# One transfer per batch for the context, key weights issued by ScalarE, and POOL's weight splits behind the normalised rows

**Profile.** How to read it: one execution, slowest core, us unless ns; L and a number is a source line. 1 busy time by engine, 2 the same in 40 slices (tenths; PEclk the granted TensorE clock), 3 DMA queues, 4 the chain that set the end, 5 groups by cost and what they waited for, 6 DMA issues and landing times.

```text
span 196.6 us, 3027 instructions; the slowest of 8 cores (194.4 to 196.6 us)
## 1 busy us (share of the span) xinstructions
PE 183.1 (93%) x1124; PEld 146.9 (75%) x1124; DVE 104.6 (53%) x239; ACT 89.2 (45%) x195; POOL 51.6 (26%) x64
## 2 busy tenths in 40 slices
PE   6149996999999999999999999999999999999993
PEld 6038884985777777778667787388898899898882
DVE  0489897599788777645855554221523311311321
ACT  3134899965798667564565654131111111112110
POOL 1166345861586412222333420003000000000000
PEclk9856999999999999999999999999999999999999
DMA  2689260019201910000000000999940000000001
GB/s 71 165 239 325 63 202 0 2 15 344 92 3 37 359 59 0 3 0 0 0 3 0 2 5 0 262 269 343 328 153 0 3 0 0 0 0 3 0 0 47
DMA packets 10378, 16.68 MB, mean 85 GB/s; under 512 B 1230, under 2 KB 8316, under 8 KB 10364
## 3 DMA queue, kind: packets, MB, share of 16 engines
q1 hardware_dynamic: 10364, 16.49, 27.0%
HBM read 16.26 MB, written 0.23 MB: 84 GB/s over the span
## 4 chain that ended last, share of the span: by engine, by line
PE 79%; ACT 8%; DVE 7%; DMA 3%; issue 1%; SPq 0%
PE bank L648 19%; PE bank L667 13%; PE bank L514 7%; PE bank L488 7%; PE bank L389 6%; ACT keys L728 5%; PE bank L343 5%; PE bank L470 4%; PE bank L612 4%; PE bank L345 3%; PE bank L344 3%; DMA ctx_raw<-in_ctx 3%; PE bank L473 3%; DVE q_l L947 3%; PE bank L398 2%; DVE rows L902 2%
## 5 line engine op out<-in xcount | busy, mean ns | idle before, releaser
L648 PE MATMUL bank<-xnT,raw 128*128 128x224 f32 (+1 forms) x188 | 40.2, 355 | 0.0
L648 PEld LDWEIGHTS bank<-xnT,raw 128*128 128x128 f32 (+1 forms) x188 | 34.9, 189 | 2.8 <-issue 1.4
L1163 DVE TENSOR_TENSOR h<-bank,sl 128x224 f32<-128x224 f32 (+1 forms) x26 | 10.2, 392 | 44.2 <-PE bank L648 36.0
L1234 POOL TENSOR_SCALAR prob<-prob,rinv 112x487 f32<-112x487 f32 x32 | 22.0, 700 | 44.6 <-DVE rinv L975 44.6
L854 ACT ACTIVATE sl<-bank 128x224 f32<-128x224 f32 (+1 forms) x26 | 9.3, 356 | 49.5 <-PE bank L648 49.5
L667 PE MATMUL bank<-raw,h 128*112 128x256 f32 (+1 forms) x120 | 30.4, 382 | 0.0
L757 ACT ACTIVATE prob<-bank,nmax 112x487 f32<-112x487 f32 x32 | 21.0, 663 | 18.3 <-DVE nmax L968 18.3
L667 PEld LDWEIGHTS bank<-raw,h 128*112 128x112 f32 (+1 forms) x120 | 20.8, 176 | 4.5 <-issue 1.5
L968 DVE TENSOR_REDUCE nmax<-bank 112x1 f32<-112x487 f32 x32 | 19.7, 659 | 5.1 <-PE bank L473 5.0
L938 DVE TENSOR_TENSOR keys<-bank,keys 64x488 fp32r<-64x488 f32 x32 | 21.2, 664 | 1.8 <-ACT keys L728 1.2
L728 ACT ACTIVATE keys<-bank 64x488 fp32r<-64x488 f32 x32 | 18.3, 570 | 4.1 <-PE bank L398 3.5
(11 more groups left out here) (113 smaller groups left out, 265.7 us busy)
## 6 DMA issues: line engine op xcount, KB each, us to landing
raw<-in_gate_upT SPq DMA_DIRECT2D x5, 1392.0 KB, 8.6
raw<-in_downT SPq DMA_DIRECT2D x5, 640.0 KB, 9.9
raw<-in_wkv SPq DMA_DIRECT2D x4, 256.0 KB, 6.9
wq<-in_wq SPq DMA_DIRECT2D x1, 1024.0 KB, 8.2
raw<-in_wkv SPq DMA_DIRECT2D x2, 512.0 KB, 9.6
raw<-in_wo SPq DMA_DIRECT2D x1, 1024.0 KB, 7.3
ctx_raw<-in_ctx SPq DMA_DIRECT2D x6, 125.0 KB
raw<-in_downT SPq DMA_DIRECT2D x10, 64.0 KB, 10.5
```

The costliest lines, as they stand in the source:

```text
L648: mm = pe.matmul(to[n % 2][0:width, 0:N], w[:, c * GU + at:c * GU + at + width], xnT[:, c, :], start=(c == 0), stop=(c == C - 1))
L1234: pool.tensor_scalar(prob[:, n % 4, 0:SK], prob[:, n % 4, 0:SK], rinv[:, n:n + 1], 1.0, ALU.mult, ALU.mult).then_inc(normed, 1)
```

**Starting point.**

| what | value |
|---|---|
| time, median of 3 runs | 218.77 us (217.46 to 224.73) |
| the profiled execution's own time | 198.36 us |
| span of its slowest core (core 3) | 196.6 us |
| PE busy | 183.1 us (93%) |
| DVE busy | 104.6 us (53%) |
| ACT busy | 89.2 us (45%) |
| POOL busy | 51.6 us (26%) |
| mean granted clock, die 0 and die 1 | 0.979, 0.989 |

**Computes.**

```python
def _layernorm(x, w, b):
    m = jnp.mean(x, axis=-1, keepdims=True)
    v = jnp.mean(jnp.square(x - m), axis=-1, keepdims=True)
    return (x - m) * jax.lax.rsqrt(v + EPS) * w + b

def xattn(x, latents, Wq, Wkv, Wo, ...):     # x: context (B, 375, 256); latents: (B, 112, 256)
    xn = _layernorm(x, ln1_w, ln1_b)
    ln = _layernorm(latents, ln2_w, ln2_b)
    q = ln @ Wq                                # Wq: 256 x 1024, 16 heads of 64
    kv = jnp.concatenate([xn, ln], axis=-2) @ Wkv
    k, v = jnp.split(kv, 2, axis=-1)
    w = softmax(q k^T * scale)                 # per head, over 375 + 112 positions
    return (w @ v) @ Wo

x = x + tanh(g_xattn) * xattn(ctx_1024, _layernorm(x), ...)
x = x + tanh(g_ffn) * moe_ffn(_layernorm(x), ...)      # 4 experts, 2 used, and a shared one
```

**Patch.** The context of a batch is loaded in one transfer in which partition p takes rows 3p to 3p+2 (3 KB in one piece) instead of three transfers of 125 rows (1 KB pieces); the order of the context positions changes with it, the same for keys and values. ScalarE issues the first two quarters of the key weights at the start of its program. POOL waits for the three normalised context tiles and the latents' tile of batch 0 before the first two weight splits. `WARM` goes from (10, 4) to (14, 4).

```diff
-WARM = (10, 4)
+WARM = (14, 4)
...
-        ctx_loaded = [[sem(f"ctx_loaded{b}_{r}") for r in range(CT)] for b in range(B)]
+        ctx_loaded = [sem(f"ctx_loaded{b}") for b in range(B)]
...
-            def load_ctx(b, r):
-                sp.dma_start(ctx_raw[:, b, r, :], ctx_in[b, r * SR:(r + 1) * SR, :]
-                             ).then_inc(ctx_loaded[b][r], 16)
+            def load_ctx(b):
+
+                sp.dma_start(ctx_raw[:, b, :, :], ctx_in[b].rearrange("(p r) d -> p r d", r=CT)
+                             ).then_inc(ctx_loaded[b], 16)
...
-            for r in range(CT):
-                load_ctx(0, r)
+            load_ctx(0)
             sp.dma_start(x1[:, :, :], x.rearrange("b l d -> l b d")).then_inc(x_in, 16)
-            load_kv(0, 0, wk_in)
-            load_kv(0, 1, wk_in)
...
-            for r in range(CT):
-                load_ctx(1, r)
+            load_ctx(1)
             load_kv(0, 2, wk_in)
             load_kv(0, 3, wk_in)
...
+            for part in range(2):
+                cols = slice(part * (INNER // 4), (part + 1) * (INNER // 4))
+                act.dma_start(wkv_raw[:, 0, :, cols],
+                              Wkv[:, cols].rearrange("(c p) n -> p c n", p=P)
+                              ).then_inc(wk_in[part], 16)
             act.wait_ge(const_set, 6)
             act.activation(unread[:, :], neghalf[:, 0:1], ACT.Exp)
             kv_weights_hi(0, 0)
...
             def context_stats(b, r):
-                dve.wait_ge(ctx_loaded[b][r], 16)
+                if r == 0:
+                    dve.wait_ge(ctx_loaded[b], 16)
                 dve.bn_stats(st[:, b, r, :], ctx_raw[:, b, r, :]).then_inc(c_stats, 1)
...
             pool.tensor_tensor(rstd[0:L, :, CT], ve[0:L, :, CT], neghalf[0:L, 0:B], ALU.pow
                                ).then_inc(x_rstd, 1)
+            pool.wait_ge(context_done, CT)
+            pool.wait_ge(latents_done, 1)
             for part in range(2):
                 kv_weights_lo(0, part, len(wk_in), wk_hi, wk_lo)
```

**Estimate beforehand.** In the first 20 us TensorE was taken to wait for the normalised context, then ScalarE's gapless key copies. Savings 2.5 + 1.2 + 0.5 - 0.2 = 4.0 us; from 218.8 us, likeliest 214.7 us, range 211.5 to 217.8.

**Effect.** Change in run time: +0.93%.

The changed kernel takes 200.79 us as the median of 20 executions (198.65 to 222.11), the kernel before 217.91 us (197.83 to 224.73). The ratio is then **1.0093, 95% interval 1.0059 to 1.0127: the change makes the kernel slower by about 1.8 us**. The profiled execution of the changed kernel took 198.65 us, with a span of 196.9 us, and it was the shortest of the twelve that count, whose slowest cores have a median span of 198.45 us; in eleven such executions of the kernel before it is 196.0 us.

What follows compares the result with a forecast made beforehand.

Steps and rivals of the forecast that it cites:

- POOL's splits slow the normalisations; moving them saves 2.5 us, all on the path: VectorE's three batch-0 normalisations: 3.72 us beside POOL's weight splits, three at the median 1.24, so about 2.5 us go.
- Context at 5.5 us, latents at 7.3, so 1.2 us more: Start loads: context reaches VectorE around 5.5 us, but latents, needed first, at 7.3; 1.2 us of the earlier arrival survives.
- 0.5 us from a better clock: Twelve key products, 3.71 us at a reduced clock: earlier start after longer warm-up may give back 0.5 us.
- 0.2 us for POOL's later splits: POOL's splits after the rows: the first, about 1.25 us, is ready about when kv_h is; 0.2 us charged.
- Behind it ScalarE's and TensorE's chain simply starts earlier, and the remaining weights have landed early enough: After the start: ScalarE's, then TensorE's gapless chain starts earlier by the whole saving, 4.0 us; remaining weights landed early enough.
- The strongest way to the other side: Start loads: ScalarE-queued weights compete, context and latents land 2.5 us later, POOL's later splits delay key products; 220.5 us.
- The base: Whole kernel: the time before the change, taken as 218.8 us, from which the forecast of 214.7 us was made.

**Why the prediction was wrong.**

**The main cause.** The change is slower, 1.0093 (1.0059 to 1.0127), because its one context transfer per batch lets the loads that batch 1 needs land late. With three pieces put back and all else kept, the median span of the cores falls from 196.3 to 194.4 us, below the 195.4 of the kernel before in that comparison, and the one time that can be compared is 197.36 us beside 198.42 and 198.43. The chain, in medians of the eight cores: batch-1 context 14.4 to 16.7 us, third quarter of the key weights 15.1 to 17.3, VectorE's first key subtraction 21.5 to 22.4. A context transfer of 125 partitions runs on 5 of 16 DMA engines in either form. SyncE now has fewer transfers to issue and reaches the query weights at 5.4 us instead of 9.2, and the other 11 engines stream them and the value weights while those five still hold the context. From 12 to 15 us the packets were slow: 4 KB took 283 ns instead of 168, at 232 GB/s instead of 300, and the context's 3 KB packets took 212 ns. With the query weights held back until the batch-1 context was in, these kept 121 ns and it landed at 14.4; with each context transfer cut into 120 and 5 partitions (15 engines and 5) it landed at 11.2, the cores fell to 193.2 us and the time to 0.992 of the kernel before.

How the late landings reach the time is shown only in part. Holding the query weights back brought the first key subtraction to 20.8 us and the median core to 195.5 us, but the time stayed at 1.0107 of the kernel before: the value weights then came late, and on the slowest core TensorE waited 2.2 us for their low part. So what is shown is that the single transfer costs; which of its effects makes the slowest core slow differs between the kernels.

**Point by point.**

*POOL's splits slow the normalisations; moving them saves 2.5 us, all on the path.* The mechanism was right and the local size too: 3.72 us became 1.05. In the kernel before, the one normalisation beside the splits took 3.049 us, the others 0.41, and it ended at 13.04 us, where POOL's second split ended at 12.89. The Trainium skill, page "SBUF — State Buffer", section "SBUF: two separate sides", says that VectorE and GpSimd share a port pair which one of them holds for a whole instruction while the other is blocked; the trace agrees. "All on the path" was not: done alone, this part ended the normalising 2.6 us earlier, but the first key subtraction 1.6 us, and the span fell by 1.7 us. The rest ended in VectorE's wait for a batch-1 `rstd` behind a weight load.

*Context at 5.5 us, latents at 7.3, so 1.2 us more.* Wrong in sign. The context is whole at 8.0 us, and the latents' statistics start at 9.5, 1.9 later than before. The weights on ScalarE's queue alone made it 9.2: 512 KB that had been queued behind the latents now run beside them. The five-engine transfer was not seen, although each piece's landing in the kernel before was there to be read. The baseline was also one core, and it was the latest: context 7.7 us against a median of 6.8. The context and weights are 887 KB (375 and 512), not 875, which changes nothing.

*0.5 us from a better clock, 0.2 us for POOL's later splits.* Nothing of the 0.5 is seen: from the end of batch 0's normalising to the first key copy the medians give 6.6 us before and 6.8 after, and that copy came 0.6 us earlier in all (19.5 to 18.9). Neither term was isolated; the longer warm-up was not run alone.

*Behind it ScalarE's and TensorE's chain simply starts earlier, and the remaining weights have landed early enough.* This step fails, and it is the one that decides. The rows that bore it out were read as ScalarE's chain, but from 22 us on VectorE has as much to do: 14 subtractions without a gap, behind the batch-1 normalisation. ScalarE's chain did start 0.6 us earlier and VectorE's 0.9 us later. The lag between them, from ScalarE's first key copy to VectorE's first key subtraction, rose from 1.5 to 3.1 us on the eight cores to 2.6 to 3.9. On the four cores where it is 3.76 us or more VectorE's two casts of batch 1 fall beside POOL's splits of the query weights and take 1.82 us instead of 0.74, its next instruction 1.34 instead of 0.40, and TensorE waits 2.0 to 2.1 us before the query projection (two more, at 3.56 and 3.72, wait 0.7 and 0.8). On the slowest core the rows are (VectorE's timeline, then TensorE's wait):

```profile
33.51 1.82 DVE L923 CAST kv_h<-val 128x488 fp32r<-128x488 f32 x2
35.36 1.34 DVE L934 TENSOR_TENSOR kv_l<-val,kv_h 128x226 fp32r<-128x226 f32 x1
...
PE bank L340 <- DVE kv_l L934: 2.1, 1, 2.1
```

The kernel before has no such wait on any core.

With the first key weights also issued by SyncE again this happened on all eight cores, and four of them saw the granted clock drop right after the wait, at a price of 1.3 us. That the slowest core rose more than the median core (198.45 against 196.0, and 196.3 against 195.2) fits this, and so do the 18 of the changed kernel's 150 comparable cores with a mean granted clock of at most 0.975: their median span is 198.15 us, that of the rest 196.2. But in seven of its twelve comparable executions the slowest core was at 0.982 or 0.983, and the profiled one has no such drop, so for the change itself this way to the slowest core is inferred, not shown.

*The strongest way to the other side.* It named the weights on ScalarE's queue, 2.5 us later landings and 220.5 us. The direction and the competition were right: that part alone made the context and the latents land 1.7 and 1.5 us later and costs about 1% (199.81 us beside 197.5 and 198.0). It is not what decides in the whole change: with the weights back on SyncE the ratio stayed at 1.0104. The costs do not add up: ScalarE's issue added 1.7 us to the median core when it alone was changed, and 0.1 of the whole change's 196.3 us went when it was taken back out; for the single transfer these are 0.8 and 1.9.

*The base.* 218.8 us was the median of three executions only; less 4.0 it gives 214.8, not 214.7. As a ratio the forecast was about 0.982, and 1.009 was measured. The greater chance, 0.56, went to a change of under 2% either way; that came, but as a loss.

**What to carry to other kernels.**

Before a saving at the start is carried to the end, follow every engine past it: the engine that comes second (here VectorE, 2 us behind ScalarE) sets the time as soon as the first is helped, and its own inputs are the loads that were never waited for. Count a transfer's landings, not its bytes: the transfers of 125 partitions ran on 5 DMA engines, and a load queued behind one had its last five landings, of 16, only after it; cut into 120 + 5 they left the median core 3.1 us shorter. Issuing a load earlier or from another queue can delay what the path needs first, as it did here, unless that has already landed.

**What the runs showed of the hardware that was not expected.**

- While the 3 KB context transfer on 5 DMA engines met 2 and 4 KB weight packets on the other 11, every size slowed together (2 KB 143 ns against 84 to 85, 3 KB 212 against 121, 4 KB 283 against 159 to 168), and the core moved 232 GB/s instead of 300 to 329. With 1 KB pieces on the same 5 engines it did not (323 GB/s), nor with 3 KB pieces over 15 (329 GB/s). With the query weights held back, so that only 1 KB packets ran beside them, the 3 KB packets took 121 ns. Why they slow each other was not tried.
- A wait of 2.1 us, with TensorE busy 0.95 of 3 us, was followed by a lower granted clock on four cores of eight and not on the other four, with the same instructions. In the changed kernel's profiled execution four cores had that wait and none the fall; with POOL's wait alone two cores, with waits of 2.1 and 1.8 us, fell to 0.50 and 0.52 from 30 to 33 us.
- Collisions of VectorE with POOL come in steps: with a lag between the two chains of 3.16 us the same two casts and the subtraction behind them took 1.1 us, with 3.56 us 2.1, with 3.76 us 3.2, on three cores of the changed kernel.
